# Query and key projections of three attentions: a batch's rows as three items of 128 partitions instead of four of 96

**Profiler page.** One profiled execution on the slowest core, in us unless ns is written; L12 is line 12 of the kernel. 1 busy time (PEld: TensorE's weight loads), 2 busy tenths in 40 slices (PEclk: granted clock), 3 DMA queues, 4 the chain that ended last, 5 costly groups with the idle time before them and its releaser, 6 DMA issues. The chain is left out here.

```text
span 3067.5 us, 37055 instructions
## 1 busy us (share of the span) xinstructions
PE 2536.7 (83%) x11736; PEld 1354.1 (44%) x11737; DVE 2154.8 (70%) x3002; ACT 1903.9 (62%) x2685; POOL 1603.9 (52%) x989
## 2 busy tenths in 40 slices
PE   6759999899998899959957874996699996549996
PEld 3423433333333343412234444995322221549995
DVE  2699999989998899737646535113777773577775
ACT  1399999999999999816723541442257772024442
POOL 2279999999999999900020110453101111117774
PEclk9889999999999999969977985997779997669997
DMA  3410000000000000141105203673411100228884
GB/s 107 141 34 0 1 0 0 11 0 1 0 0 11 1 0 1 41 85 49 39 11 106 65 24 108 170 177 91 124 46 49 47 19 2 90 84 231 228 229 139
DMA packets 118774, 196.58 MB, mean 64 GB/s; under 512 B 33522, under 2 KB 87984, under 8 KB 116528
## 3 DMA queue, kind: packets, MB, share of 16 engines
q1 hardware_dynamic: 93076, 161.34, 18.2%
q0 software_dynamic: 24320, 31.71, 4.8%
q10 hardware_dynamic: 1244, 1.87, 0.2%
HBM read 151.72 MB, written 44.50 MB: 64 GB/s over the span
## 5 line engine op out<-in xcount | busy, mean ns | idle before, releaser
L804 PE MATMUL mk_total<-mk_buf,ident 128*128 128x512 f32 x1824 | 809.0, 598 | 108.5 <-ACT mk_buf L671 79.8
L781 POOL TENSOR_TENSOR mk_buf<-mk_buf,mk_neg_max 128x2048 f32<-128x2048 f32 x134 | 608.2, 4565 | 0.0
L804 PEld LDWEIGHTS mk_total<-mk_buf,ident 128*128 128x128 f32 x1824 | 341.1, 190 | 571.5 <-issue 377.1
L720 DVE SCALAR_TENSOR_TENSOR mk_lowest<-mk_buf,tab,mk_lowest 128x1024 f32<-128x1024 f32 x418 | 537.8, 1287 | 48.8 <-ACT mk_buf L665 15.3
L1196 DVE TENSOR_REDUCE a_top<-a_slot 128x2 f32<-128x1024 f32 (+3 forms) x384 | 417.8, 1120 | 165.1 <-PE a_slot L1080 104.4
L1162 ACT ACTIVATE a_pt<-a_score 128x512 f32<-128x512 f32 (+3 forms) x768 | 371.2, 560 | 179.5 <-PE a_score L1101 109.8
L665 ACT ACTIVATE mk_buf<-keys,tab 128x1024 f32<-128x1024 f32 x382 | 449.9, 1228 | 18.6 <-PEq L439 18.6
L1080 PE MATMUL a_slot<-a_ks,a_qs 72*128 72x512 bf16 (+4 forms) x768 | 244.0, 395 | 78.5 <-DMA a_ks<-k_pieces 61.1
L675 ACT ACTIVATE mk_buf<-mk_buf,tab 128x1024 f32<-128x1024 f32 x268 | 291.6, 1135 | 19.3 <-POOL mk_buf L781 19.3
L1049 POOL CAST a_top_all<-a_top 128x16 bf16<-128x16 f32 x48 | 9.5, 198 | 538.4 <-PE a_score L1101 326.7
L1705 POOL DMA_INDIRECT m_sums<-m_e_y,m_put x120 | 190.5, 1587 | 115.9 <-ACT m_e_y L1848 78.3
(11 more groups left out here) (332 smaller groups left out, 3976.7 us busy)
## 6 DMA issues: line engine op xcount, KB each, us to landing
m_e_w<-in_moe_w SPq DMA_DIRECT2D x120, 579.0 KB, 4.3
a_ks<-k_pieces SPq DMA_DIRECT2D x144, 64.0 KB, 2.6
a_qs<-q_pieces SPq DMA_DIRECT2D x132, 64.0 KB, 2.5
q_pieces<-p_piece SPq DMA_DIRECT2D x72, 96.0 KB, 1.9
a_ks<-k_pieces SPq DMA_DIRECT2D x36, 192.0 KB
a_qs<-q_pieces SPq DMA_DIRECT2D x33, 192.0 KB
m_sums<-mk_scaled SPq DMA_DIRECT2D x16, 384.0 KB, 4.7
k_pieces<-p_piece SPq DMA_DIRECT2D x64, 96.0 KB, 1.9
```

Of the source, the lines that this page charges most:

```text
L720: nc.vector.scalar_tensor_tensor(out=out, in0=pair(q)[:, j % 2, :], scalar=column(2, q, j % 2), in1=lowest[:] if j else snap[:], op0=ALU.s ...
L781: nc.gpsimd.tensor_tensor(pair(q), pair(q), neg_max[:, (n - 1) % 2, :].unsqueeze(1).to_broadcast([P, 2, W]), ALU.subtract).then_inc(off_po ...
L804: mm = nc.tensor.matmul(total[n % 2][:, w:w + 512], k["ident"][:], pair(q)[:, u, w:w + 512], start=p == 0 and u == 0, stop=False)
```

**Timings so far.**

| what | before |
|---|---|
| median of 3 runs | 3069.03 us (3065.04 to 3070.14) |
| the profiled execution's own time | 3069.25 us |
| its span, first to last instruction | 3067.5 us |
| mean granted TensorE clock | 0.901 |
| busy over the span: TensorE, VectorE, ScalarE, GpSimd | 2536.7, 2154.8, 1903.9, 1603.9 us |
| split chain's casts (L533), 96 x 512 | 40, median 422 ns |
| transfers of pieces (L448), queries and keys | 72 and 64 |

**Computes.**

```python
qkv = (x @ Wqkv + bqkv).reshape(b, n, H, D, 3)          # first attention: H=12, D=16
key_mix = logsumexp(comp_lp + log_mix, axis=-1)         # its keys, from k, mean, logvar
...
qkv = x @ qkv_w + qkv_b                                 # second attention, causal
q, k, v = jnp.split(qkv, 3, axis=-1)
...
q = hidden_states @ Wq + bq                             # third, differential: 24 half heads of 8
k = hidden_states @ Wk + bk
v = hidden_states @ Wv + bv
```

**Change tried.** Where queries and keys are both split (second and third attention), the 384 rows of a batch are three items of 128: 128 of the query, 64 of the query with 64 of the key, 128 of the key. In the first attention the queries of two batches are three items: 128 rows of each batch, and the last 64 rows of both in one item, made by two pairs of matmuls into the two halves of the partitions. The weights of query and key stand side by side in one array, and so do the biases; the items go by batch. A mixed item's pieces go out in two transfers of 64 rows each, so that the number of transfers stays. The experts are untouched.

```diff
@@ -72,9 +72,7 @@
 
     k = {}
     par = k["par"] = {}
-    for name in ("wq", "wk", "wv"):
-        par[name] = sb("par_" + name, [HC, 2, C], F32)
-    for name, shape in (("bq", [HC, 2]), ("bk", [HC, 2]), ("bkp", [P, 2]), ("bv", [P, C]), ("wo", [P, NC4, C]), ("bo", [P, C]),
+    for name, shape in (("wqk", [HC, 2, 2 * C]), ("wv", [HC, 2, C]), ("bqk", [P, 3]), ("bkp", [P, 2]), ("bv", [P, C]), ("wo", [P, NC4, C]), ("bo", [P, C]),
                         ("gain", [P, C]), ("shift", [P, C]), ("subln", [P, 1]), ("neg_lambda", [P, 1])):
         par[name] = sb("par_" + name, shape, F32)
     k["ident"] = sb("ident", [P, P], F32)
@@ -411,11 +409,11 @@
     with ExitStack() as cx:
         def sb(name, shape, dt=F32):
             return cx.enter_context(nc.sbuf_tensor(tag + name, shape, dt))
-        wq, wk, wv, bq, bk, bkp, bv = (k["par"][x] for x in ("wq", "wk", "wv", "bq", "bk", "bkp", "bv"))
+        wqk, wv, bqk, bkp, bv = (k["par"][x] for x in ("wqk", "wv", "bqk", "bkp", "bv"))
         R = 4
-        x = sb("x", [HC, R, S])
-        rest = sb("rest", [HC, R, S])
-        piece = [sb(f"piece{i}", [HC, R, S], BF16) for i in range(3)]
+        x = sb("x", [P, R, S])
+        rest = sb("rest", [P, R, S])
+        piece = [sb(f"piece{i}", [P, R, S], BF16) for i in range(3)]
         slot = [cx.enter_context(nc.psum_tensor(f"{tag}slot{i}", [P, 512], F32)) for i in range(4)]
         ring = Slots(sem, tag + "slot", 4)
         chain = sem(tag + "chain")
@@ -424,15 +422,26 @@
         pieces_out = [sem(f"{tag}pieces_out{i}") for i in range(R)]
         ones_set = sem(tag + "ones_set")
 
-        items = [("q", c, b) for c in range(2) for b in range(B)]
         if keys is None:
-            items += [("k", c, b) for c in range(2) for b in range(B)]
+            items = [("qk", c, b) for b in range(B) for c in range(3)]
+        else:
+            items = [("q", c, b) for b in range(0, B, 2) for c in range(3)]
         splits = list(items)
-        copies = {"q": q_pieces.shape[1] // hd, "k": k_pieces.shape[1] // hd}
+
+        def rows_of(what, c, b):
+
+            if what == "qk":
+                ends = [[(0, P, q_pieces, 0, b)], [(0, 64, q_pieces, P, b), (64, P, k_pieces, 0, b)], [(0, P, k_pieces, 64, b)]]
+                return ends[c]
+            return [(0, P, q_pieces, 0, b + c)] if c < 2 else [(0, 64, q_pieces, P, b), (64, P, q_pieces, P, b + 1)]
+
+        def sends(n):
+
+            return sum(to.shape[1] // hd for _, _, to, _, _ in rows_of(*splits[n]))
 
         def sent(n):
 
-            return 16 * sum(copies[splits[m][0]] for m in range(n % R, n, R))
+            return 16 * sum(sends(m) for m in range(n % R, n, R))
         if keys is not None:
             items += [("key", i, 0) for i in range(6)]
         items += [("v", t, 0) for t in range(NT)]
@@ -440,13 +449,13 @@
             @block.sync
             def _(sp):
                 for n, (what, c, b) in enumerate(splits):
-                    out = q_pieces if what == "q" else k_pieces
-                    for i in range(copies[what]):
-
-                        sp.wait_ge((hi_ready, mid_ready, lo_ready)[i % 3], n + 1)
-                        first = i * hd + c * hd // 2
-                        sp.dma_start(out[b, first:first + hd // 2, :, :].rearrange("d c (h s) -> (d c h) s", s=S),
-                                     piece[i % 3][:, n % R, :]).then_inc(pieces_out[n % R], 16)
+                    for i in range(3):
+
+                        sp.wait_ge((hi_ready, mid_ready, lo_ready)[i], n + 1)
+                        for lo, hi, to, first, batch in rows_of(what, c, b):
+                            for copy in range(i, to.shape[1] // hd, 3):
+                                rows = to[batch, copy * hd:(copy + 1) * hd, :, :].rearrange("d c (h s) -> (d c h) s", s=S)
+                                sp.dma_start(rows[first:first + hi - lo, :], piece[i][lo:hi, n % R, :]).then_inc(pieces_out[n % R], 16)
                 if spilled is not None:
                     h_words, h_home, vals_home = spill
                     sp.dma_start(h_home, h_words).then_inc(spilled, 16)
@@ -459,7 +468,7 @@
                         sp.dma_start(vals_home[:, first * VW:(first + 4) * VW],
                                      vals[:, first:first + 4, :].rearrange("p t e -> p (t e)")).then_inc(spilled, 16)
                 for r in range(R):
-                    sp.wait_ge(pieces_out[r], sent(len(splits) + r))
+                    sp.wait_ge(pieces_out[r], 16 * sum(sends(m) for m in range(r, len(splits), R)))
 
             @block.gpsimd
             def _(pool):
@@ -478,19 +487,28 @@
                             mm = nc.tensor.matmul(out[:, 0:C], xT[0:HC, h, c * P:(c + 1) * P], wv[:, h, :],
                                                   start=h == 0, stop=h == 1)
                         elif what == "key" and c < 4:
-                            mm = nc.tensor.matmul(out[:], wk[:, h, 0:P], xT[0:HC, h, c * S:(c + 1) * S],
+                            mm = nc.tensor.matmul(out[:], wqk[:, h, C:C + P], xT[0:HC, h, c * S:(c + 1) * S],
                                                   start=h == 0, stop=h == 1)
                         elif what == "key":
-                            mm = nc.tensor.matmul(out[0:64, :], wk[:, h, P:C], xT[0:HC, h, (c - 4) * S:(c - 3) * S],
+                            mm = nc.tensor.matmul(out[0:64, :], wqk[:, h, C + P:2 * C], xT[0:HC, h, (c - 4) * S:(c - 3) * S],
+                                                  start=h == 0, stop=h == 1)
+                        elif what == "qk":
+                            mm = nc.tensor.matmul(out[:], wqk[:, h, c * P:(c + 1) * P], xT[0:HC, h, b * S:(b + 1) * S],
+                                                  start=h == 0, stop=h == 1)
+                        elif c < 2:
+                            mm = nc.tensor.matmul(out[:], wqk[:, h, 0:P], xT[0:HC, h, (b + c) * S:(b + c + 1) * S],
                                                   start=h == 0, stop=h == 1)
                         else:
-                            w = wq if what == "q" else wk
-                            mm = nc.tensor.matmul(out[0:HC, :], w[:, h, c * HC:(c + 1) * HC],
-                                                  xT[0:HC, h, b * S:(b + 1) * S], start=h == 0, stop=h == 1)
+                            mm = nc.tensor.matmul(out[0:64, :], wqk[:, h, P:C], xT[0:HC, h, b * S:(b + 1) * S],
+                                                  start=h == 0, stop=h == 1)
                     if what == "key" and c >= 4:
 
                         for h in range(2):
-                            mm = nc.tensor.matmul(out[64:P, :], wk[:, h, P:C], xT[0:HC, h, (c - 2) * S:(c - 1) * S],
+                            mm = nc.tensor.matmul(out[64:P, :], wqk[:, h, C + P:2 * C], xT[0:HC, h, (c - 2) * S:(c - 1) * S],
+                                                  start=h == 0, stop=h == 1)
+                    if what == "q" and c == 2:
+                        for h in range(2):
+                            mm = nc.tensor.matmul(out[64:P, :], wqk[:, h, P:C], xT[0:HC, h, (b + 1) * S:(b + 2) * S],
                                                   start=h == 0, stop=h == 1)
                     mm.then_inc(ring.ready[n % 4], 1)
@@ -546,8 +564,9 @@
                     if n >= R:
 
                         act.wait_ge(rest_ready, n - R + 1)
-                    nc.scalar.activation(x[:, n % R, :], slot[n % 4][0:HC, :], ACT.Identity,
-                                         bias=(bq if what == "q" else bk)[:, c:c + 1]).then_inc(ring.free[n % 4], 1)
+                    column = c if what == "qk" else c // 2
+                    nc.scalar.activation(x[:, n % R, :], slot[n % 4][:], ACT.Identity, bias=bqk[:, column:column + 1])\
+                        .then_inc(ring.free[n % 4], 1)
                 whole(0)
                 for n in range(len(splits)):
                     r = n % R
...
-    for i, n in enumerate("qkv"):
-        arrays[f"mix.W{n}"] = halves(w[:, :, i] if n == "v" else w[:, rows12, i])
+    arrays["mix.Wqk"] = halves(np.concatenate([w[:, rows12, 0], w[:, rows12, 1]], axis=1))
+    arrays["mix.Wv"] = halves(w[:, :, 2])
-    arrays["mix.bq"] = bq.reshape(2, HC).T
-    arrays["mix.bk"] = bk.reshape(2, HC).T
+    arrays["mix.bqk"] = np.stack([bq[0:P], np.concatenate([bq[P:C], bq[P:C]]), np.zeros(P, bq.dtype)], axis=1)
...
+        if g == "ffn":
+            wn = [a[p + "attn_qkv_w"][:, i * C:(i + 1) * C] for i in range(3)]
+            bn = [a[p + "attn_qkv_b"][i * C:(i + 1) * C] for i in range(3)]
+        else:
+            wn, bn = [a[p + "W" + n] for n in "qkv"], [a[p + "b" + n] for n in "qkv"]
+        rows = rows12 if g == "ffn" else rows24
+        arrays[f"{g}.Wqk"] = halves(np.concatenate([wn[0][:, rows], wn[1][:, rows]], axis=1))
+        arrays[f"{g}.bqk"] = np.concatenate([bn[0][rows], bn[1][rows]]).reshape(3, P).T
+        arrays[f"{g}.Wv"], arrays[f"{g}.bv"] = halves(wn[2]), bn[2]
...
```

(14 more changed lines are left out.)

**Forecast.** The prediction took TensorE to bound the first and second projections and VectorE the third, counting nothing for SyncE. Savings of 7.0 + 8.5 + 3.5 = 19.0 us took 3069.0 us to 3050 us, range 3042 to 3059 us.

**After the run.** New time over old: 0.9977, so close to no change.

| what | before | with the change |
|---|---|---|
| median | 3068.0 us (20 runs) | 3062.26 us (20 runs, 3055.18 to 3067.11) |
| ratio to before | | 0.9977, 95% interval 0.997 to 0.9984 |
| profiled execution, its own time | 3069.25 us | 3057.75 us |
| its span | 3067.5 us | 3056.0 us |
| mean granted TensorE clock | 0.901 | 0.903 |

The kernel is faster, by 0.23%: some 7 us by the ratio (5 to 9 by its interval), 5.7 us by the medians. 19 us were forecast, and 3062.26 us lies above the range's upper end of 3059 us.

The account below looks back on a forecast made before the run.

Parts of the forecast that it names:

- Second projection: TensorE sets the pace, four items fewer give 7.0 us: Second projection: TensorE bounds it at 1.74 us an item; sixteen items become twelve, saving 7.0 us.
- Third projection: 8.5 us: Third projection: VectorE bounds it, its casts 2.12 us apart; four items fewer save 8.5 us.
- SyncE some 6 us behind at the end: Third projection: 16 transfers a batch take SyncE 7.9 us against 6.4 us for three items; nothing counted for the lag.
- four buffers allow 8 us: Third projection: four buffers cover about 8 us of SyncE lag, and value tiles of over 10 us cover the last transfers.
- First projection: 3.5 us, a packed item costs no more than another: First projection: TensorE, busy nearly throughout, loses two of eight items, saving 3.5 us; packed items cost the same as others.
- The instructions on 128 partitions take the time of those on 96: All three projections: an instruction on 96 or 128 partitions by 512 takes the same time.
- the first step: All three projections: the change takes out a quarter of the query and key items, at each stretch's price per item.
- The strongest way to the other side: Behind the first projection: mean TensorE clock 0.01 lower costs some 28 us, giving 3078 us; slower by over 0.2%: chance 0.03.

**Why the prediction was wrong: SyncE was left out of one bound and priced without regard to rows in the other.**

**The main cause.** The change was forecast to save 19.0 us and saved about 5 to 7 us (ratio 0.9977, 0.997 to 0.9984), because it left the number of transfers as it was while the items became fewer, and replaced transfers of 96 rows by transfers of 128 and of 64 rows, and so made SyncE the slowest engine of the second and the third projection. A transfer of 64 rows of 1,024 bytes holds SyncE for 0.64 us, one of 128 rows for 0.49 us. With the transfers of the mixed item (64 rows of the query and 64 of the key, sent apart) joined to whole ones in the second projection alone, that stretch fell from 42.75 us to 36.11 us and the kernel to 3057.26 us, 0.9958 (0.9945 to 0.9971) of before.

**"Second projection: TensorE sets the pace, four items fewer give 7.0 us": the work per item was right, the bound was not.** It held for the kernel before, where TensorE needed 6.9 us a batch (4 x 1.72) and SyncE 5.6 us (12 x 0.47 for 96 rows), and with the transfers joined the stretch saved 6.9 us. In the changed kernel SyncE needed 6.8 us a batch (6 x 0.49 + 6 x 0.64) against 5.2 us of TensorE (3 x 1.72). Even at the forecast's 0.49 us for every transfer it would have been 5.9 us, above TensorE: with twelve transfers of 128 rows a batch instead of nine the stretch took 38.99 us instead of 36.11 us. The prediction looked at TensorE and VectorE here and never at SyncE. The account of this stretch closes: of the 6.9 us that the joined transfers give, 3.9 us went into three waits of VectorE's casts for a transfer, and 2.7 us into the value tiles behind them (10.74 us for 48 matmuls instead of 8.07 us); that leaves 0.3 us, and 0.2 us were measured. The waits of the changed kernel in this stretch, us in all and number:

```profile
  DMA k_pieces<-p_piece: 3.9, 3
```

**Why the value tiles cost more.** TensorE stood idle for 4.64 us ahead of them, where before it was 1.00 us:

```profile
1631.72 8.07 PE L478 MATMUL p_slot<-par_wv,x1nT 96*128 96x192 f32 x48 [1.00 <-DVE vals L515]
```

The granted clock, by stretch, of the change (first two rows) and of before (the last); PEclk is the number ahead of the DMA share:

```profile
1623.30:1628.50 5.20, 5.13 (x16) 5.13 (x17) 1.88 (x7) 0.00 (x0) 0.00 (x0) 0.50 0.53 147
1628.50:1634.20 5.70, 5.62 (x34) 5.32 (x32) 2.90 (x9) 0.00 (x0) 0.00 (x0) 0.97 0.01 3
```

```profile
1631.70:1640.00 8.30, 8.07 (x48) 7.77 (x48) 4.86 (x15) 0.00 (x0) 0.00 (x0) 1.00 0.15 44
```

A granted clock of 0.50 is 1.2 GHz of 2.4 GHz: the first four of the twelve tiles, 16 matmuls, took 5.1 us instead of 2.7 us (a third of 8.07 us). A late cast thus cost twice, once as a wait and once through the clock of what followed. With the transfers joined both went together, and with twelve whole transfers a batch both came in part: 1.2 us of waits, 2.20 us of idle time, and 9.75 us for the 48 matmuls. It isn't a price per microsecond of idle time, though: in the third projection the same 48 matmuls took 11.08 us behind an idle time of 3.01 us before, and 10.34 us behind one of 5.29 us after.

```profile
2191.17 11.08 PE L478 MATMUL p_slot<-par_wv,x3T 96*128 96x192 f32 x48 [3.01 <-DVE vals L515]
```

```profile
2183.98 10.34 PE L487 MATMUL p_slot<-par_wv,x3T 96*128 96x192 f32 x48 [5.29 <-DVE vals L533]
```

**"Third projection: 8.5 us": the lag was seen, priced too low and judged harmless.** The prediction had SyncE some 6 us behind at the end and held that four buffers allow 8 us. The first half of that took 0.49 us for every transfer (a figure that held a pause: the 96-row transfers before took 0.47 us back to back). Of 16 transfers a batch 8 have 64 rows: 8 x 0.49 + 8 x 0.64 = 9.0 us a batch against 6.4 us of VectorE, where 7.9 us were forecast. SyncE was at work from 2152.1 to 2191.2 us, 39 us instead of 31.6 us; some 2 us of this are the first item's pieces, which it had to wait for, and 1 us is one slow transfer (1.50 us).

The second half failed as well. VectorE waited from the sixth item on, for the second item's buffer:

```profile
2155.36 0.53 SPq L458 DMA_DIRECT2D q_pieces<-p_piece  x1
...
2160.66 3.20 SPq L458 DMA_DIRECT2D k_pieces<-p_piece  x6
...
2162.82 0.43 DVE L551 CAST p_piece<-p_x 128x512 bf16<-128x512 f32 x1 [1.14 <-DMA k_pieces<-p_piece]
```

The second item was cast by 2153.6 us, so SyncE was 1.7 us late when it began to send it at 2155.36 us; the last of its eight transfers began at 2160.66 us and landed 2.1 us later (one of the eight was slow, 1.50 us, which is 0.9 us of the wait of 1.14 us). A buffer is free only when all transfers of its item have landed. An estimate from these figures: of the 8.5 us that four items last (4 x 2.12), 8 x 0.64 = 5.1 us and 2.0 us of landing go off, which leaves 1.4 us of lag for a mixed item, not 8 us; at 0.49 us a transfer it would be 2.6 us, still less than the 6 us that were forecast.

VectorE's casts waited 6.8 us in all; 8.5 - 6.8 is 1.7 us, the value tiles gave 0.7 us (11.08 us before, 10.34 us after), and 2.5 us were saved. With six buffers instead of four the wait for transfers was all but gone, and the stretch, at 47.34 us, ended 1.9 us behind SyncE's last transfer. The waits of the change in this stretch:

```profile
  DMA k_pieces<-p_piece: 6.8, 5
```

**"First projection: 3.5 us, a packed item costs no more than another": 2.7 us; the items went as forecast, the packed ones cost more.** TensorE's query items went from 13.8 us to 11.0 us. The pairs of matmuls that fill the two halves of a packed item do run side by side, 0.01 or 0.02 us apart, but a packed item took 1.88 us from its start to the next (106.39 to 108.27 us) and a pair of whole ones 3.60 us, against 1.72 us for an item of before: each change between the two widths cost about 0.16 us, and there are four, 0.6 us in all.

**"The instructions on 128 partitions take the time of those on 96": right.** The cast's median is 427 ns instead of 422 ns, the subtraction's 692 instead of 689 ns; the first step, a quarter of the items gone, rests on this and held.

**"The strongest way to the other side is a lower mean clock, by 0.01": it did not come.** The profiled execution had 0.903 after 0.901; the median of 20 executions was 0.900, and that of 14 executions of the kernel before 0.901. By the forecast's own figure, some 28 us for 0.01, a difference of 0.001 would cost some 3 us. Whether that was paid isn't shown, and it would not explain the 13 us that are missing.

**What is shown and what is not.** That the transfers are the bound of the second projection is shown by joining them, in the stretch and in the kernel's time. That their size weighs more than their number is shown, in one profiled execution, by sending twelve a batch in whole rows: 38.99 us, between 36.11 us with nine and 42.75 us with six of the twelve halved. For the third projection it is shown that its end is SyncE's last transfer once there are six buffers; joined transfers were not tried there. With six buffers the two stretches became 6.4 us shorter and the kernel's median only 2.3 us, which stays unexplained. Why 64 rows are dearer than 128 isn't shown. The Trainium skill, "SBUF — State Buffer", in the section "Door 1: The DMA port swizzle", says that partitions 0 to 63 reach 8 of the 16 DMA ports of SBUF, and 64 to 127 the other 8, and its table gives about half the limit of the rate for either half; by that, 64 rows would take about as long as 128 (an estimate from the table's limits). The rates of the trace agree, 124 and 247 GB/s, but it has the 64 rows holding SyncE longer (0.64 against 0.49 us). The same page, in "Can I just issue two DMAs to hit both halves?", says that two such transfers don't make up for one over all partitions, and there the runs agree: two of 64 rows took 1.28 us, one of 128 rows 0.49 us. With one of the halves sent from ScalarE's queue the second projection took 42.42 us, as ScalarE was then held for 2.0 us a batch; but three transfers of 64 rows and three of 128 rows went out of the two queues side by side in 2.1 us, where one queue takes 3.4 us for as many (3 x 0.64 + 3 x 0.49). That speaks against a full common path as the cause of the 0.64 us and doesn't settle it.

**What to carry to other kernels.**

When a change packs work into fewer, fuller items, price every engine per new item, the queue that issues the transfers too: what is not packed with the rest keeps its number, and the engine behind it can become the bound. Look in the profile of before for transfers with as many rows as the change makes (here two rows of another stage, with twice the bytes per row: 608 ns for 64 rows, 472 ns for 128) ahead of taking the price of the shape that goes. When buffers are to cover a lag, take off the time to issue all transfers of one item and the time of landing. Where a packed item is made of halves with two destinations, place the destinations next to each other, so that it leaves in one transfer over all partitions.

**What the runs showed of the hardware that was not expected.**

- A transfer of half the rows was dearer than a whole one: 64 rows of 1,024 bytes held SyncE for 0.64 us, 96 rows for 0.47 us, 128 rows for 0.49 us. With 2,048 bytes a row, in the mixture of the kernel before, it was about 0.65 us for 64 rows, so for these the bytes hardly counted. The 96 rows, 18 transfers of the kernel before one behind the other:

```profile
2178.66 8.53 SPq L448 DMA_DIRECT2D k_pieces<-p_piece  x18
```

- It made no difference whether the rows were those of partitions 0 to 63 or 64 to 127 (0.59 and 0.60 us, neighbours in the timeline of a batch).
- The longer hold shows at the transfer issued behind one of 64 rows. With the change, the first transfer of 128 rows behind those of 64, and the first of 64 rows behind whole ones:

```profile
1612.19 0.58 SPq L458 DMA_DIRECT2D k_pieces<-p_piece  x1
...
1615.29 0.46 SPq L458 DMA_DIRECT2D q_pieces<-p_piece  x1
```

- During the transfers of 64 rows the DMA engines were less than half busy, and they moved half as many bytes a second. The changed kernel, 3.2 us of such transfers and 2.3 us of whole ones; the last two columns are the DMA share and GB/s:

```profile
1608.90:1612.10 3.20, 3.20 (x9) 1.51 (x8) 3.06 (x6) 2.59 (x4) 0.00 (x0) 1.00 0.47 124
1612.90:1615.20 2.30, 2.30 (x7) 0.99 (x6) 1.46 (x3) 0.62 (x2) 0.00 (x0) 1.00 0.77 247
```

- ScalarE and SyncE issued transfers side by side, six in 2.1 us where one queue takes 3.4 us for as many (3 x 0.64 + 3 x 0.49), but a compute engine that issues is held meanwhile: three transfers of 64 rows took ScalarE 2.0 us.
- In the second projection an idle time of 4.64 us ahead of a run of small matmuls was followed by 5.2 us at a granted clock of 0.50; one of 1.00 us was not.
